# Projection phase: rounded halves and normalisation moved from VectorE to ScalarE, with a new order of work in each step

### What does this kernel compute?

```python
mod = (_silu(L0_c) @ L0_wmod).reshape(1, 6, 1, -1)
sa, ca, ga, sb, cb, gb = (mod[:, i] for i in range(6))
h = _layernorm(x, axis=-1) * (1 + ca) + sa
q, k, v = jnp.split(h @ w_qkv, 3, axis=-1)       # 16 heads of 32
q, k = apply_rope(q, cos, sin), apply_rope(k, cos, sin)
q = layernorm(q, ln_scale, ln_bias)              # over the 32 of a head
k = layernorm(k, ln_scale, ln_bias)
a = tril(einsum('bhnd,bhmd->bhnm', q, k) ** 4)
x = x + ga * ((a / a.sum(-1)) @ v @ w_out)
h = _layernorm(x, axis=-1) * (1 + cb) + sb
x = x + gb * ffn(h)
```

### What does the change do?

ScalarE instead of VectorE writes the rounded half of h (`hT_parts[..][0]`), the rounded fp16 half of q and k (now straight from PSUM, beside the float32 `qkT`) and the normalised x (as x * rstd + shift, where VectorE makes the shift, -mean * rstd). TensorE waits for the rounded half of q and k before it overwrites that PSUM. Within a step VectorE takes `bn_stats` ahead of `hvar`, and `hsum` and `hmean` ahead of `qkn`; ScalarE takes the copy of v first; GpSimd takes `qk_rest` last, after `cent`. SyncE's program is not changed.

```diff
@@ -197,6 +197,7 @@
         x_mv = sb("x_mv", [P, 2])
         x_std = sb("x_std", [P, 1])
         x_rstd = sb("x_rstd", [P, 1])
+        x_shift = sb("x_shift", [P, 1])
         xn = [sb(f"xn{i}", [P, E]) for i in range(2)]
         hT = sb("hT", [P, KT, P])
         hT_parts = [[sb(f"hT_{part}{i}", [P, KT, P], F32R) for part in ("round", "rest")] for i in range(2)]
@@ -227,6 +228,7 @@
         aggregate_open = sem("aggregate_open")
         xstd_done = sem("xstd_done")
         xrstd_done = sem("xrstd_done")
+        xshift_done = sem("xshift_done")
         xn_ready = sem("xn_ready")
         xT_ready = sem("xT_ready")
         hT_ready = sem("hT_ready")
@@ -348,6 +350,7 @@
                     t = s - 3
                     wait(pe, qkn_ready, t + 1)
                     wait(pe, qkT_ready, t)
+                    wait(pe, round_ready, t)
                     for c in range(QK // P):
                         mm = pe.transpose(qkT_ps[:, c * P:(c + 1) * P], qkn[:, c * HPG:(c + 1) * HPG, :], ident[:, :])
                     mm.then_inc(turned, 1)
@@ -384,34 +387,34 @@
                                       table[:, 1:2, 0:HALF].broadcast_to([P, QKH, HALF]), ALU.mult)
                     dve.tensor_tensor(rot_sin[:, :, HALF:D], qk_ps[odd][:, :, 0:HALF],
                                       table[:, 1:2, HALF:D].broadcast_to([P, QKH, HALF]), ALU.mult).then_inc(parts_ready, 1)
-                if live(s + 1):
-                    t = s + 1
-                    wait(dve, hT_ready, t + 1)
-                    wait(dve, v_summed, t - 1)
-                    dve.tensor_copy(hT_parts[odd][0][:, :, :], hT[:, :, :]).then_inc(hT_rounded, 1)
+                if live(s + 2):
+                    t = s + 2
+                    wait(dve, x_loaded[par], dmas(t, par) + 16)
+                    wait(dve, xrstd_done, t)
+                    dve.bn_stats(x_stats[:, :], x_in[par][:, :]).then_inc(xstat_done, 1)
                 if live(s - 2):
                     t = s - 2
                     wait(dve, csq_ready, t + 1)
                     dve.tensor_reduce(hvar[:, :], csq[:, :, :], AX.X, ALU.add).then_inc(hvar_ready, 1)
                 if live(s + 2):
                     t = s + 2
-                    wait(dve, x_loaded[par], dmas(t, par) + 16)
-                    wait(dve, xrstd_done, t)
-                    dve.bn_stats(x_stats[:, :], x_in[par][:, :]).then_inc(xstat_done, 1)
                     wait(dve, xstat_done, t * 2 + 1)
-                if live(s - 3):
-                    t = s - 3
-                    wait(dve, qkT_ready, t + 1)
-                    wait(dve, round_stored[odd], dmas(t, odd))
-                    dve.tensor_copy(qk_round[odd][:, :, :].rearrange("p c n -> p (c n)"), qkT[:, :]).then_inc(round_ready, 1)
-                if live(s + 2):
-                    wait(dve, xn_ready, s + 2)
+                    wait(dve, xn_ready, t)
                     dve.sem_inc(aggregate_open, 1)
                     dve.bn_aggr(x_mv[:, :], x_stats[:, :]).then_inc(xstat_done, 1)
+                if live(s - 1):
+                    t = s - 1
+                    wait(dve, rot_ready, t + 1)
+                    dve.tensor_reduce(hsum[:, :], rot[:, :, :], AX.X, ALU.add).then_inc(hsum_done, 1)
                 if live(s - 2):
                     t = s - 2
                     wait(dve, hstd_ready, t + 1)
                     dve.reciprocal(hrstd[:, :], hstd[:, :]).then_inc(hrstd_ready, 1)
+                if live(s - 1):
+                    t = s - 1
+                    wait(dve, hsum_done, t + 1)
+                    wait(dve, cent_ready, t)
+                    dve.tensor_scalar(hmean[:, :], hsum[:, :], 1.0 / D, None, ALU.mult).then_inc(hmean_ready, 1)
                 if live(s + 2):
                     t = s + 2
                     wait(dve, xstd_done, t + 1)
@@ -425,16 +428,7 @@
                 if live(s + 2):
                     t = s + 2
                     wait(dve, xrstd_done, t + 1)
-                    wait(dve, xT_ready, t - 1)
-                    dve.tensor_scalar(xn[par][:, :], x_in[par][:, :], x_mv[:, 0:1], x_rstd[:, :],
-                                      ALU.subtract, ALU.mult).then_inc(xn_ready, 1)
-                if live(s - 1):
-                    t = s - 1
-                    wait(dve, rot_ready, t + 1)
-                    dve.tensor_reduce(hsum[:, :], rot[:, :, :], AX.X, ALU.add).then_inc(hsum_done, 1)
-                    wait(dve, hsum_done, t + 1)
-                    wait(dve, cent_ready, t)
-                    dve.tensor_scalar(hmean[:, :], hsum[:, :], 1.0 / D, None, ALU.mult).then_inc(hmean_ready, 1)
+                    dve.tensor_scalar(x_shift[:, :], x_mv[:, 0:1], x_rstd[:, :], -1.0, ALU.mult, ALU.mult).then_inc(xshift_done, 1)
 
             steps(dve, step)
 
@@ -442,6 +436,11 @@
         def _(act):
             def step(s, par):
                 odd = 1 - par
+                if live(s - 1):
+                    t = s - 1
+                    wait(act, v_summed, t + 1)
+                    wait(act, v_stored[odd], dmas(t, odd))
+                    act.activation(v_out[odd][:, :], v_ps[:, :], ACT.Copy).then_inc(v_ready, 1)
                 if live(s + 1):
                     t = s + 1
 
@@ -456,26 +455,37 @@
                     wait(act, cent_ready, t + 1)
                     wait(act, hvar_ready, t)
                     act.activation(csq[:, :, :], cent[par][:, :, :], ACT.Square).then_inc(csq_ready, 1)
+                if live(s + 1):
+                    t = s + 1
+                    wait(act, hT_ready, t + 1)
+                    wait(act, v_summed, t - 1)
+                    act.activation(hT_parts[odd][0][:, :, :], hT[:, :, :], ACT.Copy).then_inc(hT_rounded, 1)
                 if live(s - 3):
                     t = s - 3
                     wait(act, turned, t + 1)
-                    wait(act, round_ready, t)
                     wait(act, rest_ready, t)
                     act.activation(qkT[:, :], qkT_ps[:, :], ACT.Identity, bias=keep["qk_bias"][:, :],
                                    scale=keep["qk_scale"][:, :]).then_inc(qkT_ready, 1)
-                if live(s - 1):
-                    t = s - 1
-                    wait(act, v_summed, t + 1)
-                    wait(act, v_stored[odd], dmas(t, odd))
-                    act.activation(v_out[odd][:, :], v_ps[:, :], ACT.Copy).then_inc(v_ready, 1)
                 if live(s - 2):
                     t = s - 2
                     wait(act, hvar_ready, t + 1)
+                    wait(act, hrstd_ready, t)
                     act.activation(hstd[:, :], hvar[:, :], ACT.Sqrt, bias=eps[:, :], scale=1.0 / D).then_inc(hstd_ready, 1)
                 if live(s + 2):
                     t = s + 2
                     wait(act, xstat_done, t * 2 + 2)
                     act.activation(x_std[:, :], x_mv[:, 1:2], ACT.Sqrt, bias=eps[:, :]).then_inc(xstd_done, 1)
+                if live(s - 3):
+                    t = s - 3
+                    wait(act, round_stored[odd], dmas(t, odd))
+                    act.activation(qk_round[odd][:, :, :].rearrange("p c n -> p (c n)"), qkT_ps[:, :], ACT.Identity,
+                                   bias=keep["qk_bias"][:, :], scale=keep["qk_scale"][:, :]).then_inc(round_ready, 1)
+                if live(s + 2):
+                    t = s + 2
+                    wait(act, xshift_done, t + 1)
+                    wait(act, xT_ready, t - 1)
+                    act.activation(xn[par][:, :], x_in[par][:, :], ACT.Identity, bias=x_shift[:, :],
+                                   scale=x_rstd[:, :]).then_inc(xn_ready, 1)
 
             steps(act, step)
 
@@ -495,14 +505,6 @@
                     wait(pool, v_summed, t - 1)
                     pool.tensor_tensor(hT_parts[odd][1][:, :, :], hT[:, :, :], hT_parts[odd][0][:, :, :].bitcast(F32),
                                        ALU.subtract).then_inc(hT_split, 1)
-                if live(s - 3):
-                    t = s - 3
-                    wait(pool, round_ready, t + 1)
-                    wait(pool, rest_stored[odd], dmas(t, odd))
-
-                    pool.tensor_tensor(qk_rest[odd][:, :, :].rearrange("p c n -> p (c n)"), qkT[:, :],
-                                       qk_round[odd][:, :, :].rearrange("p c n -> p (c n)"),
-                                       ALU.subtract).then_inc(rest_ready, 1)
                 if live(s - 1):
                     t = s - 1
                     wait(pool, hmean_ready, t + 1)
@@ -510,6 +512,15 @@
                     wait(pool, csq_ready, t - 1)
                     pool.tensor_tensor(cent[odd][:, :, :], rot[:, :, :],
                                        hmean[:, :].unsqueeze(2).broadcast_to([P, QKH, D]), ALU.subtract).then_inc(cent_ready, 1)
+                if live(s - 3):
+                    t = s - 3
+                    wait(pool, round_ready, t + 1)
+                    wait(pool, qkT_ready, t + 1)
+                    wait(pool, rest_stored[odd], dmas(t, odd))
+
```

(3 more changed lines are left out.)

### Where does the old version spend its time?

How to read it: one execution, slowest core, us unless ns; L and a number is a source line. 1 busy time by engine, 2 the same in 40 slices (tenths; PEclk the granted TensorE clock), 3 DMA queues, 4 the chain that set the end, 5 groups by cost and what they waited for, 6 DMA issues and landing times. The chain is left out here.

```text
span 3188.8 us, 64959 instructions
## 1 busy us (share of the span) xinstructions
PE 2936.1 (92%) x25008; PEld 1647.0 (52%) x25008; DVE 2312.2 (73%) x3105; ACT 1731.8 (54%) x2156; POOL 321.1 (10%) x207
## 2 busy tenths in 40 slices
PE   6888969999899998999989998699999999999997
PEld 4777733344456665665656565234444444444443
DVE  4999978987888878888788887576455554545453
ACT  2433447888788887888878887342222222222221
POOL 2767730000000000000000000110000000000000
PEclk8999979999999999999999999799999999999999
DMA  4333342201221012210131100321010101001000
GB/s 147 87 90 90 93 117 58 54 28 28 58 55 38 28 28 62 55 48 15 28 78 38 58 18 8 112 86 36 5 40 1 41 1 40 26 15 40 1 14 14
DMA packets 161860, 149.86 MB, mean 47 GB/s; under 512 B 79649, under 2 KB 128801, under 8 KB 161569
## 3 DMA queue, kind: packets, MB, share of 16 engines
q1 hardware_dynamic: 152288, 112.27, 12.4%
q0 software_dynamic: 9280, 33.56, 3.1%
HBM read 103.84 MB, written 41.94 MB: 46 GB/s over the span
## 5 line engine op out<-in xcount | busy, mean ns | idle before, releaser
L756 ACT ACTIVATE squares<-score_ps 128x1024 f32<-128x1024 f32 (+3 forms) x1152 | 1075.4, 954 | 271.2 <-PE score_ps L688 250.1
L861 DVE TENSOR_TENSOR powers<-squares 128x1024 f32<-128x1024 f32 x708 | 838.8, 1217 | 221.3 <-ACT squares L756 219.4
L709 PE MATMUL num_ps<-powers,v_grp 128*32 128x512 f32 (+3 forms) x4608 | 739.0, 566 | 91.8 <-ACT den L748 59.8
L720 PE MATMUL den_ps<-powers,ones 128*32 128x512 f32 (+3 forms) x4608 | 718.8, 565 | 0.0
L1090 PE MATMUL ring<-hT_mid,w_gate 128*128 128x512 f16 x1536 | 359.6, 385 | 21.7 <-DVE hid L1302 12.4
L1193 ACT ACTIVATE silu<-ring,unscale 128x512 f32<-128x512 f32 x128 | 87.7, 685 | 527.7 <-PE ring L1090 527.7
L688 PE MATMUL score_ps<-q_stack,k_stack 128*32 128x512 f16 (+3 forms) x4096 | 373.8, 359 | 0.0
L1090 PE MATMUL ring<-hT_mid,w_up 128*128 128x512 f16 x1536 | 352.6, 379 | 0.0
L1104 PE MATMUL y_ps<-w_down,kept 128*128 128x512 f16 x1536 | 340.1, 382 | 10.6 <-DVE kept L1342 10.6
L709 PEld LDWEIGHTS num_ps<-powers,v_grp 128*32 128x32 f32 x4608 | 224.6, 110 | 209.7 <-DVE powers L851 62.0
L688 PE MATMUL score_ps<-first_q,k_stack 128*32 128x512 f16 (+3 forms) x3072 | 324.4, 359 | 0.0
(11 more groups left out here) (148 smaller groups left out, 3408.6 us busy)
## 6 DMA issues: line engine op xcount, KB each, us to landing
k_stack<-qk_scr SPq DMA_DIRECT2D x112, 128.0 KB, 4.5
x_in<-in_x SPq DMA_DIRECT2D x32, 256.0 KB, 2.9
v_scr<-v_out SPq DMA_DIRECT2D x32, 256.0 KB, 2.0
qk_scr<-qk_round SPq DMA_DIRECT2D x32, 256.0 KB, 2.6
qk_scr<-qk_rest SPq DMA_DIRECT2D x32, 256.0 KB, 2.8
first_q<-qk_scr SPq DMA_DIRECT2D x64, 128.0 KB, 3.3
v_grp<-v_scr SPq DMA_DIRECT2D x32, 256.0 KB, 4.7
q_stack<-qk_scr SPq DMA_DIRECT2D x64, 128.0 KB, 3.2
```

The costliest lines, as they stand in the source:

```text
L709: mm = pe.matmul(num_ps[hh * D:(hh + 1) * D, n0:], v_grp[:, i, hh * D:(hh + 1) * D], powers[u % POWBUF][:, h, n0:], start=(i == 0), stop=( ...
L720: mm = pe.matmul(den_ps[hh * D:(hh + 1) * D, n0:], ones[:, :], powers[u % POWBUF][:, h, n0:], start=(i == 0), stop=(st == chunk_end[j]))
L756: act.activation(squares[u % SQBUF][:, :, n0:], score_ps[u % SCOREBUF][:, :, n0:], ACT.Square).then_inc(squares_ready, 1)
L861: dve.tensor_tensor(powers[u % POWBUF][:, :, :], sq, sq, ALU.mult).then_inc(dve_powers, 1)
```

### How long did it take before?

| what | value |
|---|---|
| median of 3 runs | 3192.18 us (3191.31 to 3195.02) |
| profiled execution, its own time | 3190.31 us |
| its span | 3188.8 us |
| projection | about 40 to 430 us of the span |
| busy in 240 to 280 us: PE, DVE, ACT, POOL | 35.49, 37.91, 14.23, 29.96 us of 40 |
| granted TensorE clock there | 0.91 of full speed |
| VectorE in 150 to 300 us, mean ns of one: rot_cos, two of rot_sin | 1225, 681, 681 |
| hT_round, qk_round, xn | 418, 1433, 1439 |
| x_stats (`bn_stats`), x_mv (`bn_aggr`), x_rstd | 684, 169, 164 |
| hvar, hsum, hmean, hrstd, qkn | 1220, 1206, 182, 314, 2279 |
| ScalarE there: hT (four a step), csq, qkT, v_out, hstd, x_std | 456, 1062, 1190, 586, 317, 294 |
| GpSimd there: rot, hT_rest, qk_rest, cent | 2469, 1501, 2625, 1915 |
| qk_rest in the timeline, step by step in turn | 2.14, 3.10 us |
| issue of the store of qk_rest to the next load of x, in turn | 1.01, 0.61 us |

### Faster or slower?

About level: a run takes 0.25% more time than it did.

The kernel after the change takes 3200.46 us (median of 17 runs, 3197.40 to 3205.45), before it 3191.87 us in the same comparison (17 runs, 3188.13 to 3196.84): ratio 1.0025, 95% interval 1.0018 to 1.0033. It became slower by about 8.6 us; the forecast was 3188 us, faster by about 4.

What follows compares the result with a forecast made beforehand. VectorE bound the projection; freeing it alone would give 3150 us, but a loop through the load of x keeps the step near 12 us. Steady steps cost 0 to 8 us, the ends return about 8: 3188 us, range 3164 to 3208.

Steps and rivals of the forecast that it cites:

- The bound before: Projection before the change: VectorE binds it, busy 37.9 of 40 us, while TensorE waits 15.2 us in 150 for xn.
- The ring: Load of x, bn_stats, hmean, cent, qk_rest, its store, next load: 12.3 us a step, so the step hardly changes.
- the shorter qk_rest: GpSimd's qk_rest at 2.14 us, where the mean is 2.63; the loop then takes 11.8 us a step.
- the 0.1 of handing over: Last term of the loop through the load of x: some 0.1 us a step for handing over.
- The stretch from bn_stats to cent: VectorE's loop terms: bn_stats 0.68, hvar 1.22, bn_aggr 0.17, hsum 1.21, reciprocal 0.31, hmean 0.18, handing over 0.1 us.
- The slower case: qkn beside GpSimd stretches qk_rest to 3.10 us in every step: step 12.8 us, kernel 3207 us; slower had chance 0.30.
- the price put on the ring: Steady steps of the projection: over some 27 steps the loop costs 0 to 8 us.
- what the first and last steps give back: Ends of the projection, with no store ahead of the load or no load: they give back about 8 us.

### Why was the prediction wrong, and where it was right?

**The cause.** The kernel became slower, 3200.46 us against 3191.87, since the new order closes a ring through the load of x. GpSimd subtracts qk_rest (the fp16 rest of q and k) behind cent (the rotated q and k less their mean, hmean); SyncE issues the next load of x behind the store of qk_rest; and VectorE takes bn_stats of that load ahead of hvar, hsum and hmean, on which the next cent waits. Once round takes 12.44 us, the step before the change 12.01. With the load issued ahead of the stores of q and k, and nothing else changed, the step fell to 9.71 us and the kernel to 3129.84 us. With qk_rest put back ahead of cent it took 3146.55 us, with hvar put back ahead of bn_stats 3179.29 us. So the ring is shown from three of its sides, each by one edit.

**The bound before: borne out.** The prediction had VectorE bind the projection before the change. Three of its instructions went to ScalarE (busy 14.23 us of 40 before; the prediction read 15, which changes nothing), VectorE's busy time fell from 37.9 to 20.9 us of 40, and in the kernel with the early load TensorE becomes the limit, busy 40.00 of 40 us. That kernel is 62 us faster than the kernel before; the ring took all of this and 9 us more. That the early load would have given nothing without the moved work is argued and not shown: before the change no engine waited for the load, but no run has it alone.

**The ring: right, its length too.** It was forecast at 12.3 us a step, and 11.8 with the shorter qk_rest. The terms named add up to 12.39 and 11.90, since the 0.1 of handing over was left out of both sums. Two neighbouring steps of the timeline take 11.96 and 13.01, mean 12.49. Two terms were off: cent was put at 1.92 us and takes 2.80, and qk_rest at 2.63 and takes 2.14, together 0.39 more. The stretch from bn_stats to cent nearly cancels this: 3.87 by the sum of the single durations, 3.49 in these two steps, where the instructions overlap a little. That the sum comes out so close is in part luck.

**The slower case: half right.** The prediction's way to a slower kernel was that qkn (VectorE's multiply of cent by hrstd, which runs beside GpSimd) stretches qk_rest to 3.10 us in every step. qkn begins beside cent and stretches that, by about as much: cent and qk_rest take 4.94 us together, where that case had 5.02. Its step of 12.8 us was too long by about that stretch from bn_stats to cent.

**The step that failed: the price put on the ring, and what the first and last steps give back.** The prediction priced the steady steps at 0 to 8 us and let the ends return about 8, a figure for which it gave no working. The two profiled executions give the ledger; these rows of SyncE's queue are its ends, the kernel before and then after.

```profile
41.38 5.35 SPq L314 DMA_DIRECT2D x_in<-in_x  x3
...
389.29 0.40 SPq L314 DMA_DIRECT2D x_in<-in_x  x1
...
447.78 0.37 SPq L326 DMA_DIRECT2D qk_scr<-qk_rest  x1
```

```profile
39.52 5.75 SPq L316 DMA_DIRECT2D x_in<-in_x  x3
...
401.62 0.40 SPq L316 DMA_DIRECT2D x_in<-in_x  x1
...
455.62 0.37 SPq L328 DMA_DIRECT2D qk_scr<-qk_rest  x1
```

From the load of tile 6 (at 89.07 before, 90.59 after) to that of tile 31, 25 steps: 311.03 us against 300.22, 10.81 more. From the last load to the last store of qk_rest: 54.00 against 58.49, 4.49 less; this part did give back. From the first load to that of tile 6: 51.07 us against 47.69, 3.38 more; this part was expected to give back and took. The first steps do run faster, but qk_rest of the first tile now waits for a cent (store of the rounded half to store of the rest 4.74 us, before 2.21), and the load of tile 6 stands behind it; with qk_rest put back ahead of cent this part took 47.64 us.

So the steady steps cost 10.8 us and not 0 to 8, and the ends return 1.1 us and not 8. Each of the two was off by about 7 us from the middle of what was forecast, and with either one put right the sum would have come out slower by some 3 us. Together they make 9.7 us. The spans of the two executions differ by 11.3 us: in the one after, the projection began 1.86 us earlier, and what follows it, where the code is the same, took 3.5 us longer (over the six profiled executions that stretch takes 2737 to 2745 us). The medians differ by 8.6.

**Why the steady steps were priced too low.** The ring's own sum, 12.39 against 11.98 for the step before, is 0.41 us a step, 11 us over 27 steps; even the 12.3 as stated gives 8.6, which the range took for its upper end. Its lower end came from the short qk_rest beside an undisturbed cent, and after the change no step had that: cent took 2.80 us in the mean. The kernel before already showed that of qkn and GpSimd's subtraction the one that begins second is the longer: where qk_rest was short, it began first, and qkn took 2.85 us. In one such step, on GpSimd and on VectorE:

```profile
229.85 2.14 POOL L503 TENSOR_TENSOR qk_rest<-qkT,qk_round 128x1024 f16<-128x1024 f32 x1 [0.71 <-DVE qk_round L406]
...
230.22 2.85 DVE L423 TENSOR_TENSOR qkn<-cent,hrstd 128x1024 f32<-128x1024 f32 x1
```

**What stays open.** How much of the 0.43 us a step comes from cent's stretch alone: with qkn held back until cent was done, cent took 1.92 us, but qkn took 3.05 and closed another ring of 12.55 us, and the kernel took 3202.76 us.

### What carries over to other kernels?

When work leaves a full engine, don't price it by that engine's new sum: follow each wait of the new order once round, DMA issues included, until it comes back to its own next step. Here the longest such ring was the step, with no engine full. A load that is issued in program order behind a store inherits all that the store waits for; issue it as soon as its buffer is free. For pipelines of few steps, price the first and last steps (here off by 7 us) one by one from the order in which their first stores and loads come, not as a share of the steady gain.

### What did the runs show of the hardware?

VectorE's qkn and GpSimd's subtractions, each with two operands in SBUF, did not run side by side at full speed: the one that began second took longer by nearly what was left of the first. After the change qkn begins at 221.40 and takes 1.23 us, cent begins at 221.70 and takes 2.70 in place of 1.92. With qkn held back until cent is done, qk_rest begins first and keeps its 2.14 us; qkn begins 0.17 us later, takes 3.05 us and ends 1.08 us after it:

```profile
225.20 2.14 POOL L523 TENSOR_TENSOR qk_rest<-qkT,qk_round 128x1024 f16<-128x1024 f32 x1
...
225.37 3.05 DVE L428 TENSOR_TENSOR qkn<-cent,hrstd 128x1024 f32<-128x1024 f32 x1 [2.29 <-POOL cent L515]
```

In these rows the order of beginning alone decides which of the two is longer.

The Trainium skill, page SBUF — State Buffer, section SBUF: two separate sides, says this of the port pair that VectorE and GpSimd share: "The shared pair is an **exclusive lock**, not a bandwidth split", taken by whichever begins first, also by a VectorE operation with two SBUF inputs. These rows agree with it: 3.05 us for a qkn that takes 1.23 when it begins first. They fit the limit to two SBUF inputs as well: in the kernel after, the qk_rest that begins at 224.36 runs beside the end of the two rot_sin (223.79 to 225.07), which have one operand in PSUM, and keeps its 2.14 us; in the kernel before, the cent that begins at 222.94 runs beside rot_cos (222.85, 1.23 us), which has one operand in PSUM too, and keeps its 1.91.
